# A four-layer decoder block: coupled net by halves of the tokens, narrow layers in array halves, the next phase's keys in its last round, and heads of 64 by a table of steps

**Profile.** How to read it: one execution, slowest core, us unless ns; L and a number is a source line. 1 busy time by engine, 2 the same in 40 slices (tenths; PEclk the granted TensorE clock), 3 DMA queues, 4 the chain that set the end, 5 groups by cost and what they waited for, 6 DMA issues and landing times.

```text
span 1443.6 us, 19446 instructions
## 1 busy us (share of the span) xinstructions
PE 1259.7 (87%) x6943; PEld 787.4 (55%) x6945; DVE 697.1 (48%) x1993; ACT 474.2 (33%) x895; POOL 281.6 (20%) x372
## 2 busy tenths in 40 slices
PE   4999979959999986479999779997599897999997
PEld 2555444334657661354554469996345455666664
DVE  5666263384355537667565542222736782222214
ACT  1254434411221226313444213332356531222220
POOL 5100010023000000212102432222432343222220
PEclk9699989969999997778999869999799998999999
DMA  9993010010000000000000477764300033444425
GB/s 245 260 280 99 1 55 0 0 59 0 1 0 0 1 22 12 1 2 19 1 2 30 142 209 215 217 209 137 114 1 1 31 112 109 150 152 148 150 73 176
DMA packets 106332, 124.04 MB, mean 86 GB/s; under 512 B 15394, under 2 KB 90782, under 8 KB 106238
## 3 DMA queue, kind: packets, MB, share of 16 engines
q1 hardware_dynamic: 99246, 103.92, 25.3%
q0 software_dynamic: 6992, 18.88, 3.5%
HBM read 73.92 MB, written 48.86 MB: 85 GB/s over the span
## 4 chain that ended last, share of the span: by engine, by line
PE 78%; DVE 8%; issue 6%; ACT 3%; POOL 1%; DMA 1%; SPq 1%; another core or an unknown queue 0%; DVEq 0%; POOLq 0%; ACTq 0%
PE bank L1146 9%; PE bank L798 5%; PE bank L724 5%; PE bank L1180 5%; PE bank L1222 5%; PE bank L1189 5%; PE bank L707 4%; PE bank L818 4%; PE bank L859 3%; PE bank L1001 3%; PE bank L862 3%; PE bank L911 2%; PE bank L665 2%; PE bank L956 2%; PE bank L1011 1%
## 5 line engine op out<-in xcount | busy, mean ns | idle before, releaser
L1146 PE MATMUL bank<-scratch 128*128 128x320 f32 (+3 forms) x480 | 153.8, 478 | 0.6 <-issue 0.6
L1639 POOL TENSOR_SCALAR rstd<-mv 128x4 f32<-128x4 f32 x36 | 8.8, 246 | 642.0 <-DVE mv L1770 626.8
L1989 DVE TENSOR_REDUCE scratch<-bank 128x2 f32<-128x308 f32 x256 | 104.0, 472 | 56.5 <-PE bank L798 56.2
L1146 PEld LDWEIGHTS bank<-scratch 128*128 128x128 f32 (+1 forms) x480 | 87.1, 185 | 61.8 <-issue 30.5
L1293 ACT ACTIVATE scratch<-bank 128x512 f32<-128x512 f32 x192 | 99.1, 603 | 62.2 <-PE bank L825 48.4
L2498 DVE TENSOR_TENSOR scratch<-scratch,bank 128x320 f32<-128x320 f32 (+3 forms) x60 | 31.4, 525 | 171.1 <-PE bank L1146 159.3
L798 PE MATMUL bank<-scratch 32*128 32x308 f32 x512 | 81.9, 520 | 3.8 <-DVE scratch L1989 1.7
L724 PE MATMUL bank<-weights,scratch 128*128 128x256 f32 x320 | 75.7, 393 | 8.0 <-DVE scratch L1942 3.1
L1262 ACT ACTIVATE scratch<-bank 128x512 f32<-128x512 f32 x56 | 31.6, 601 | 154.2 <-PE bank L665 153.7
L1180 PEld LDWEIGHTS bank<-scratch 128*128 128x128 f32 x624 | 77.3, 195 | 2.6 <-issue 0.7
L1180 PE MATMUL bank<-scratch 128*128 128x128 f32 x624 | 77.6, 279 | 0.3 <-issue 0.3
(11 more groups left out here) (381 smaller groups left out, 2216.9 us busy)
## 6 DMA issues: line engine op xcount, KB each, us to landing
scratch<-in_L_ffn_W SPq DMA_DIRECT2D x47, 512.0 KB
x_slots<-zeros SPq DMA_DIRECT2D x1, 17680.0 KB, 77.7
scratch<-y_back SPq DMA_DIRECT2D x16, 512.0 KB, 7.5
scratch<-in_L_ffn_w_gate SPq DMA_DIRECT2D x16, 352.0 KB
scratch<-in_L_ffn_w_up SPq DMA_DIRECT2D x16, 352.0 KB
x_slots<-zeros SPq DMA_DIRECT2D x1, 5200.0 KB, 95.6
scratch<-x_slots SPq DMA_DIRECT2D x39, 130.0 KB, 3.2
y_back<-zeros SPq DMA_DIRECT2D x1, 4352.0 KB, 39.6
```

What stands on the lines that cost most here:

```text
L1146: last = pe.matmul(bk[0:fn, 0:n], w[s][:, k, m * P:m * P + fn], moving(k), start=k == 0, stop=k == DK - 1)
L1989: dve.tensor_reduce(v["mx"][:, TPC * c + t, r, 2 * m:2 * m + 2], bk[:, 0:2 * M].rearrange("p (e k) -> p e k", k=M), AX.X, ALU.max)\
```

**Old kernel.**

| what | before |
|---|---|
| median of 3 runs | 1432.57 us (1430.25 to 1433.01) |
| the profiled execution, time | 1445.63 us |
| the profiled execution, span | 1443.6 us |
| TensorE busy in the span | 1259.7 us, 87% |
| VectorE, ScalarE, GpSimd busy | 697.1, 474.2, 281.6 us |
| share of the last-ending chain on TensorE | 78% |
| mean granted TensorE clock | 0.922 of full speed |

**Computes.**

```python
# L0_ffn, y = layernorm(x); gf = global net of the mean over the tokens
out = y
for r in range(3):
    h = gelu(out @ w1 + b1)            # 256 -> 256
    h = gelu(h @ w2 + b2)              # 256 -> 128
    h = gelu(h @ w3 + b3)              # 128 -> 64
    tf = sigmoid(h @ w4 + b4)          # 64 -> 1
    coupling = 0.1 + adaptive_range * (0.7 * gf + 0.3 * tf - 0.5) * 2.0
    out = out + coupling * twist(out)
x = x + tanh(g_ffn[0]) * out

# L1_xattn, y = layernorm(x), 8 heads of 64, 154 keys
q, k, v = y @ Wq, ctx @ Wk, ctx @ Wv
attn = softmax(einsum('bihd,bjhd->bhij', q, k) * 64 ** -0.5)
x = x + tanh(g_xattn[1]) * (einsum('bhij,bjhd->bihd', attn, v) @ Wout + bout)
```

**Change tried.** The coupled net now goes by halves of the tokens (two chunks each): while one half is in its third and fourth layer and its state update, the other is in its first and second. The third layer puts two chunks into the two column halves of the array and into one bank (the outputs of one chunk at partitions 0 to 63, of the other at 64 to 127), and one activation empties both; the fourth layer reads these as two row halves of the array, without padding. The state's two parts are announced one by one. In the last round the keys and values of the attention of layer 1 are computed between the steps of the coupled net, emptied by ScalarE, and the final states and layer-norm statistics of the chunks are interleaved; the last two chunks' final states fall into the attention's phase, and the wait between the phases is gone. The attention follows one table of steps on all engines, on two rings of four banks. Its row-maximum scores are now two matmuls of 64 rows each, one in each row half of the array, with the unpadded keys, in place of one of 128 rows with the padded ones; the padded buffer is gone.

```diff
-                v["QT"] = scratch.take((MT, T))
-                v["Kz"] = scratch.take((MT * B, hpm, M))
-                v["Kr"] = scratch.take((MT * B, hpm, 32))
-                v["KTs"] = scratch.take((MT, B * M))
-                v["O"] = scratch.take((2, TPC, HD))
-                v["rden"] = scratch.take((2, 16))
...
-        ATT = [("front", 0), ("front", 1), ("back", 0), ("front", 2), ("tail", 0), ("back", 1),
-               ("front", 3), ("tail", 1), ("back", 2), ("tail", 2), ("back", 3), ("tail", 3)]
+        def coupling_steps():
+            o = [("yT", 0), ("first", 0, 0), ("yT", 1), ("first", 0, 1), ("yT", 2), ("second", 0, 0), ("yT", 3),
+                 ("first", 0, 2), ("global", 1), ("third", 0, 0), ("global", 2), ("first", 0, 3), ("global", 3),
+                 ("fourth", 0, 0), ("second", 0, 1)]
+            for r in (1, 2):
+                for h in range(2):
+                    a = r - 1 + h
+                    o += [("state", r - 1, 2 * h), ("first", r, 2 * h), ("third", a, 1 - h),
+                          ("state", r - 1, 2 * h + 1), ("first", r, 2 * h + 1), ("fourth", a, 1 - h), ("second", r, h)]
+            o += [("state", 2, 0), ("keys", 0), ("keys", 1), ("third", 2, 1), ("state", 2, 1), ("keys", 2), ("keys", 3),
+                  ("fourth", 2, 1), ("fin", 0), ("stats", 0), ("values", 0), ("state", 2, 2), ("normal", 0),
+                  ("fin", 1), ("stats", 1), ("values", 1), ("state", 2, 3), ("normal", 1)]
+            return o
+        STEPS64 = [
+            ("yT", 0), ("fin", 2), ("queries", 0, 0), ("queries", 0, 1), ("queries", 0, 2), ("stats", 2),
+            ("queries", 0, 3), ("fin", 3), ("max", 0, 0), ("yT", 1), ("max", 0, 1), ("queries", 1, 0),
+            ("max", 0, 2), ("queries", 1, 1), ("normal", 2), ("queries", 1, 2), ("stats", 3), ("max", 0, 3),
+            ("queries", 1, 3), ("max", 1, 0), ("negm", 0), ("scores", 0, 0), ("scores", 0, 1), ("yT", 2),
+            ("weights", 0), ("max", 1, 1), ("av", 0, 0, 0), ("av", 0, 0, 1), ("normal", 3), ("queries", 2, 0),
+            ("queries", 2, 1), ("max", 1, 2), ("queries", 2, 2), ("max", 1, 3), ("queries", 2, 3), ("av", 0, 0, 2),
...
+            ("weights", 1), ("turn", 1, 3), ("av", 3, 0, 0), ("av", 3, 0, 1), ("scores", 3, 1), ("av", 3, 0, 2),
+            ("turn", 2, 0), ("turn", 2, 1), ("av", 3, 0, 3), ("av", 3, 1, 0), ("turn", 2, 2), ("av", 3, 1, 1),
+            ("av", 3, 1, 2), ("av", 3, 1, 3), ("turn", 2, 3), ("out", 1), ("turn", 3, 0), ("turn", 3, 1),
+            ("next stats", 1), ("turn", 3, 2), ("turn", 3, 3), ("next normal", 1), ("out", 2), ("next stats", 2),
+            ("next normal", 2), ("out", 3)]
...
-                        for i in range(TPC):
-                            q0 = c * CH + i * P
-                            for m in range(MT):
-                                bk = RB.take(pe, p, "mxs", c, i, m)
-                                pe.matmul(bk[:, 0:hpm * M], v["QT"][:, m, q0:q0 + P],
-                                          v["Kz"][:, m * B + b, :, :].rearrange("p h k -> p (h k)"),
-                                          start=True, stop=True).then_inc(RB.filled, 1)
...
+                    if what == "fin":
+                        final_state(1, c)
+                    elif what == "yT":
+                        transpose_y(p, v, c, RP)
+                    elif what == "queries":
...
+                    elif what == "max":
+                        t = i[0]
+                        q0 = c * CH + t * P
+                        if c == 0 and t == 0:
+                            pe.wait_ge(RP.read, RP.n(p, "keys", MT - 1))
+                        for mp in range(MT // 2):
+                            if t == 0:
+                                pe.wait_ge(RP.read, RP.n(p, "q", c, 2 * mp + 1))
+                            bks = [RQ.take(pe, p, "mxs", c, t, mp, e) for e in range(2)]
+                            for m in (2 * mp, 2 * mp + 1):
+                                for e in range(2):
                                     half = slice(64 * e, 64 * (e + 1))
+                                    last = pe.matmul(bks[e][:, m % 2 * M:(m % 2 + 1) * M], v["QT"][half, m, q0:q0 + P],
+                                                     v["KTs"][half, m, b * M:(b + 1) * M], start=True, stop=True)
+                                    if m % 2:
+                                        last.then_inc(RQ.filled, 1)
...
+                state = [v["yT"], v["yS"]]
+                for what, n, *i in coupling_steps():
+                    if what == "yT":
+                        transpose_y(p, v, n, RP)
+                    elif what == "first":
+                        r, c = n, i[0]
                         cs = slice(c * CH, (c + 1) * CH)
-                        if r:
-                            pe.wait_ge(state_made, NC * (r - 1) + c + 1)
+                        if r == 0:
+                            pe.wait_ge(RP.read, RP.n(p, "yT", c, DK - 1))
                         for m in range(DK):
-                            bk = RC.take(pe, p, r, "l1", c, m)
+                            bk = RP.take(pe, p, r, "l1", c, m)
                             for k in range(DK):
-                                last = pe.matmul(bk[:], v["w1"][:, k, m * P:(m + 1) * P], st[r % 2][:, k, cs],
+                                if r and m == 0:
+                                    pe.wait_ge(state_made, 2 * (NC * (r - 1) + c) + k + 1)
+                                last = pe.matmul(bk[:], v["w1"][:, k, m * P:(m + 1) * P], state[r % 2][:, k, cs],
                                                  start=k == 0, stop=k == DK - 1)
-                            last.then_inc(RC.filled, 1)
+                            last.then_inc(RP.filled, 1)
...
-                        bk = RC.take(pe, p, r, "l3", c)
-                        pe.matmul(bk[0:64, :], v["w3"][:], v["h2"][:, cs], start=True, stop=True).then_inc(RC.filled, 1)
...
-                        bk = RC.take(pe, p, r, "l4", c)
-                        pe.matmul(bk[:], v["w4r"][:], v["h3"][:, cs], start=True, stop=True).then_inc(RC.filled, 1)
...
+                    elif what == "third":
+                        r, h = n, i[0]
+                        pe.wait_ge(RP.read, RP.n(p, r, "l2", 2 * h + 1))
+                        bk = RP.take(pe, p, r, "l3", h)
+                        for e in range(2):
+                            c = 2 * h + e
+                            last = pe.matmul(bk[64 * e:64 * (e + 1), :], v["w3"][:], v["h2"][:, c * CH:(c + 1) * CH],
+                                             start=True, stop=True)
+                        last.then_inc(RP.filled, 1)
+                    elif what == "fourth":
+                        r, h = n, i[0]
+                        pe.wait_ge(RP.read, RP.n(p, r, "l3", h))
+                        bks = [RP.take(pe, p, r, "l4", 2 * h + e) for e in range(2)]
+                        for e in range(2):
+                            half = slice(64 * e, 64 * (e + 1))
+                            pe.matmul(bks[e][:], v["w4r"][half], v["h3"][half, h * CH:(h + 1) * CH], start=True, stop=True)                              .then_inc(RP.filled, 1)
...
+                    elif what == "keys":
+                        if n == 0:
+                            pe.wait_ge(w_loaded[2], 16 * len(loads[2]))
+                        bk = RP.take(pe, 2, "keys", n)
+                        pe.matmul(bk[:, 0:B * M], nx["Wk"][:, 0, n * P:(n + 1) * P], ctxT[:, 0, :], start=True, stop=False)
+                        pe.matmul(bk[:, 0:B * M], nx["Wk"][0:CD - P, 1, n * P:(n + 1) * P], ctxT[0:CD - P, 1, :],
+                                  start=False, stop=True).then_inc(RP.filled, 1)
+                    elif what == "values":
+                        ctx_rows(2, nx, "v", nx["Wv"], RP, ctxT, [n])
...
-                if 0 < p < 5:
+                if p in (1, 3, 4):
...
+            def next_values(p, v, b):
+                hd, HD = v["hd"], v["HD"]
+                if b == 0:
+                    act.wait_ge(kv_clear, 2)
+                bk = RP.get(act, p, "v", b, 0)
+                st.did(act.activation(v["V"][:, b, :, 0:hd], bk[:, 0:HD].rearrange("p (h d) -> p h d", d=hd), ACT.Copy))
+                st.wait()
+                act.sem_inc(RP.read, 1)
+                act.sem_inc(v_made, 1)
...
+                    elif what == "keys":
+                        bk = RP.get(act, 2, "keys", n)
+                        act.activation(nx["KTs"][:, n, :], bk[:, 0:B * M], ACT.Copy).then_inc(RP.read, 1)
...
+                for m in range(v["MT"]):
+                    pool.wait_ge(RP.read, RP.n(p, "keys", m))
+                    k = v["KTs"][:, m, :].rearrange("p (b k) -> p b k", k=M)[:, :, P:M]
+                    for e in range(2):
+                        ins = pool.tensor_scalar(v["Kr"][:, m, :, e, 0:MR], k, hmask[:, e:e + 1], None, ALU.mult)
+                        if e == 0:
+                            st.did(ins)
```

(124 more changed lines are left out.)

326 lines of the change are left out of this document (195 added, 131 removed).

**Outcome.** The kernel now needs 4.6% less time.

| what | before | after |
|---|---|---|
| median | 1431.4 us (1430.2 to 1433.0) | 1365.1 us (1364.2 to 1367.2) |
| ratio to before | | 0.954, 95% interval 0.952 to 0.955 |
| the profiled execution, time and span | 1445.63, 1443.6 us | 1367.15, 1365.4 us |
| TensorE busy in the span | 1259.7 us, 87% | 1221.3 us, 89% |
| mean granted TensorE clock | 0.922 | 0.935 |

The kernel is 66.3 us faster. The two profiled spans differ by more, 78.2 us, because the profiled execution of before was some 14 us above its median. So the traces are compared over the stretch that the change touches: from the coupled net's first layer-norm statistics to the first statistics of the next phase, behind the attention. Windows of before; the columns are start and end, length, busy us (instructions) of TensorE, its weight loads, VectorE, ScalarE and GpSimd, granted clock, DMA share, GB/s.

What follows compares the result with a forecast made beforehand. TensorE was taken to bound both changed phases; savings of 10.7 (narrow layers), 17 (maxima), 19 (stretch before the maxima), 5 (rounds) and 6 us (attention's gaps) sum to 58 us, from 1432.6 to 1375 us, range 1356 to 1400 us.

Steps and rivals of the forecast that it cites:

- TensorE bounds both phases: Coupled rounds and attention: TensorE busy 28.24 of 30.00 us a round and 46.64 of 49.90 us a chunk, at full clock.
- The third and fourth layer take half: Coupled rounds: each layer's 3.58 us a round halves in array halves, saving 3.58 us a round, 10.7 us in three.
- The row maxima take half: Attention: two row halves at once remove half of 8.57 us a chunk, 4 x 4.3 = 17 us.
- The stretch from the last round to the first maxima: Before the attention's maxima: keys, values and statistics fill TensorE idle time and restore its clock, 19 of 25 us counted.
- gaps in the rounds: Coupled rounds: TensorE idle time, 1.8 us of each round and the start, gives 5 us.
- What the clock alone gave: Last round to first maxima: TensorE clocks of 0.69 and 0.84 cost its work another 3.2 and 4.2 us.
- The attention's gaps: Attention: TensorE gaps of 3.3 us a chunk, 13 us, of which 6 us are gained.
- this last danger: Attention's maxima: VectorE needs 7.6 us a chunk against TensorE's new 4.3 us, so the gain needs queries in between.
- halves that overlap: Attention's 64-row scores: 64 instructions of 641 ns covering only 25.3 us were taken to show that array halves overlap.
- The strongest way to be slower: Longer in-order rings make TensorE wait a microsecond at some seventy steps, eating the whole gain: 1445 us; slower given 0.04.

**Why the prediction was right, and where its terms were wrong.**

The main cause of the 66.3 us is that TensorE, which bounds both phases, has less idle time and shorter work in the stretch that changed: from the coupled net's start to the attention's end its idle time fell from 42.6 to 10.2 us and its busy time from 304.4 to 266.8 us, and the stretch from 347.0 to 277.0 us. The greatest single share is the order of the attention's steps: with the old order put back alone the kernel took 1382.5 us, 17.4 us more. Next come the halves of the coupled net (10.4 us), the fourth bank for the scores (9.3), the narrow layers in array halves (7.4), the keys and values in the last round (7.3) and the maxima in array halves (4.6, with wide spread). Each was undone by itself, so these shares may overlap and need not be additive; they come to some 56 of 66.3 us. The removed wait between the phases was not tried alone.

Step by step:

1. TensorE bounds both phases, so its work and its gaps are what counts. Right in the rounds and in the attention: in the changed kernel it is busy 41.8 of 42.0 us in a stretch of the attention and 25.8 of 25.8 us in a round, at full clock, and every piece of its work that was put back lengthened the changed stretch. The exception is the part between the last fourth layer and the first row maxima: there the last-ending chain is VectorE's (289.1 to 309.8 us in the changed kernel; before, most of 291.1 to 316.5 us), and what counted was how much of TensorE's work could be put beside it.

2. The third and fourth layer take half, 10.7 us less. Right in kind, too large: put back on the whole array they cost 7.4 us. Two such matmuls take 1.72 us one after the other and 1.01 to 1.06 us in halves, not 0.86, and the wide layer behind each takes 3.63 in place of 3.43 us. The prediction halved the time and left out both that a pair takes more than half and that the wide layer behind it takes longer.

3. The row maxima take half, 17 us less. This is the term that was too large by most. With the maxima over all 128 rows the kernel took 1369.7 us, 4.6 us more, and the changed stretch 8.8 us more, with 10.0 us more of TensorE busy time. A step of maxima fell from 2.08 to 1.25 us, and the queries behind it rose by 0.19 us: 10 us in all, not 17. Short matmuls (154 columns) in many alternations with whole-array work are where the extra 0.2 us weigh most. The Trainium skill says in "TensorEngine Tiling (Array Packing)", section "Key Properties", that changing the tiling mode drains TensorE; the 0.19 to 0.20 us on each wide step behind a narrow one agree with that, though half of it, 0.10 us, also followed a wait of 0.08 us between two instructions over the whole array.

4. The stretch from the last round to the first maxima gives 19 us, gaps in the rounds 5. Together with the narrow layers the prediction had 34.7 us up to the first maxima, and the traces show 155.5 to 120.3 us, 35.2. The split was off: with the rounds layer by layer over all tokens the kernel took 10.4 us more, twice the 5 set down for the rounds and their start. With the keys and values of the attention put back behind its first queries it took 7.3 us more, and TensorE was busy 1.9 of the 8.8 us behind the last fourth layer. The clock came back: TensorE was granted 0.69 and 0.84 of full speed while it waited between the phases, and 1.00 in the same stretch after the change. What the clock alone gave, 7.4 us in the prediction, was not measured apart.

5. The attention's gaps give 6 us. Too small by far. From the first maxima on, TensorE idle time went from 191.4 - 177.3 = 14.1 to 156.7 - 154.2 = 2.5 us, 11.7 less; and the worth of the order is greater still, 17.4 us. With the old order on the new kernel TensorE idled 16.2 us behind the first maxima: 5.2 us for the negated maxima, 3.4 us before the outputs, 3.7 us before queries and turned outputs, and 3.0 us for VectorE at the maxima, which empties four banks in 1.8 us, for which TensorE now has 1.25 us of work. The prediction saw this last danger and was right that the steps in between remove it: in the changed kernel no idle time of TensorE's matmuls is put down to VectorE's maxima. The larger part, the waits at every border between front, back and tail, it had at 6 of 13 us, and nearly all of them closed.

6. One gain was not seen at all. The change lays the rings out anew, four banks in place of three for the scores, and this the prediction took only as a risk. With the rule of three banks put back the kernel took 9.3 us more, and the 64-row scores, whose matmuls the change leaves alone, went from 18.0 back to 24.6 us. Before, they covered 25.3 us; the prediction read this as halves that overlap. It was a sign of the opposite: a round's first layers, 32 instructions of the same 512 columns over the whole array, took 14.16 us in the chain of before, 0.44 us each, so 64 of them are 28.3 us one by one and 14.2 us in perfect pairs, and 25.3 us is near the first. Of the two pairs of a group of four heads, the second took 1.93 us, no less than one after the other (4 x 0.44 us), and the first 1.35 us; with four banks both took 1.13 us. The Trainium skill says in "TensorEngine Tiling (Array Packing)", section "Gotcha 1: PSUM Pressure", that row tiles write to different PSUM banks and that row tiling raises the pressure on them; these durations agree.

7. The strongest way to be slower, a microsecond of waiting at some seventy steps, did not come about: 2.5 us of idle time in the whole attention.

So the total, 58 us forecast and 66.3 measured, was near partly by luck: terms too large (maxima, narrow layers) stood against terms too small (the attention's order, the rounds) and one that was missing (the fourth bank). On the attention alone the prediction had 23 us and the traces show 34.7.

**What to carry to other kernels.**

Count what an array half gives by the pair's measured time and by the wide step behind it, not by half: here 0.64 us of an ideal 1.04 a step. Two row halves run together only while the bank of each is free (two column halves wrote into one bank here); if a pair takes the time of two, look at the ring first. Judge overlap by the time that a count of instructions covers, set beside the same count over the whole array, and not by their mean duration: 64 instructions of some 640 ns covered 25.3 us with little overlap and 18.0 us with much. And when work is taken from TensorE, its steps have to be mixed with others at the pace of the engine that empties the banks, or part of the gain turns into waits.

**What the runs showed of the hardware that was not expected.**

- Going from 64-row or 64-column matmuls back to the whole array lengthened the next wide group by 0.19 to 0.20 us: 3.63 against 3.43 us for eight instructions, 1.91 against 1.72 us for four. About half of it, 0.10 us, also followed a wait of 0.08 us in the middle of a wide group (3.61 us for eight).
- Two 64-row f32 matmuls of 512 columns took 1.06 us together where two over the whole array took 1.72 us; with 154 columns, eight took 1.25 us where the same columns over the whole array took 2.08 us.
- VectorE's maximum over two runs of 154 took 470 to 478 ns a bank in every kernel looked at.
